# Fills, routing steps and the last gates put elsewhere in a two-layer graph and mixture-of-experts kernel

### Which function is being tuned?

```python
x = x + L0_gnn(layernorm(x), adj)   # scale * (adj @ x + beta * x) @ kernel + bias
x = x + L0_ffn(layernorm(x))        # top 2 of 8 by logits, softmax of the two, gelu experts
x = x + L1_gnn(layernorm(x), adj)   # where(adj < 1, exp(-(1/adj - 1)^2 / 0.5), 0) @ (x @ W + B)
x = x + L1_ffn(layernorm(x))        # top 2 of 8, softmax of the two, relu experts
# an expert: (act(x @ W1[e] + b1[e])) @ W2[e] + b2[e], with H = 256
```

### What does the change do?

Four things move; no arithmetic is added or taken away.

- The zero fills of `xs_d` take their zeros from the last result buffer (`yb[NY - 1]`, 1 KB for each partition) instead of `hT[1]` (2 KB). Fill 0 is issued behind the norms of the first half instead of at unit 28 of pass 0; fills 1 and 2 behind the first scatter instead of ahead of it. Each scatter waits for its own buffer's fill, and the first result to use that buffer (block 4) waits for all three.
- Beside the blocks of groups 0 and 2, the first two `add_graph` steps and `graph_rows` 1 and 2 come ahead of block 0, and the routing steps come one block sooner (group 1) or two (groups 3 and 4).
- Within pass 3 the routing of group 2 takes a step in every unit instead of every second: `choose` at 42 instead of 46, `place` at 44 instead of 48.
- `gates(4)` moves from block 10 of group 2 to block 2 of group 3.

```diff
         xT = [sb(f"xT{s}", [P, SL]) for s in range(2)]
         hT = [sb(f"hT{s}", [P, 2, SL]) for s in range(2)]
         yb = [sb(f"yb{s}", [P, 2, D]) for s in range(NY)]
+        zeros = yb[NY - 1][:, :, :].rearrange("p s d -> p (s d)")
         YL = [AG[:, s * BK * 2:(s + 1) * BK * 2].rearrange("p (k j d) -> p k j d", k=2, d=D) for s in range(2)]
         XL = [XNR[:, 4 * s:4 * s + 4, :] for s in range(2)]
         xTf = [sb(f"xTf{s}", [P, BK]) for s in range(2)]
...
         loaded = [sem(f"loaded{s}") for s in range(NS)]
         saved = [sem(f"saved{s}") for s in range(NS)]
         consts = sem("consts")
-        filled = sem("filled")
+        filled = [sem(f"filled{i}") for i in range(3)]
         kx_ready = sem("kx_ready")
         prod = sem("prod")
         diag = sem("diag")
...
                 ins = pool.memset(carry[nt][:, :, :], 1.0)
             ins.then_inc(consts, 1)
             power(CH0[2], CH[2], 2)
-            pool.memset(hT[1][:, :, :], 0.0).then_inc(consts, 1)
+            pool.memset(yb[NY - 1][:, :, :], 0.0).then_inc(consts, 1)
             pool.wait_ge(consts, 12)
             for nt in carry:
                 ins = pool.memset(carry[nt][:, :, 0:1], 0.0)
...
 
             def send_rows(g):
                 pool.wait_ge(slots_ready, g + 1)
-                if g < 2:
-                    pool.wait_ge(filled, 16 * 6)
+                pool.wait_ge(filled[BUF[g]], 16)
                 h = HALF_OF[g]
                 for k in range(2):
                     for j in range(FIRST[g], FIRST[g] + TILES[g]):
...
 
             def fill(i):
                 v = xs_d[i].rearrange("(p s) d -> p (s d)", p=P)
-                z = hT[1][:, :, :].rearrange("p c d -> p (c d)")
                 n = ROOM[i] * SL * D // P
-                w = n // BK * BK
-                pool.dma_start(v[:, 0:w].rearrange("p (c d) -> p c d", d=BK),
-                               z.unsqueeze(1).to_broadcast([P, w // BK, BK])).then_inc(filled, 16)
-                pool.dma_start(v[:, w:n], z[:, 0:n - w]).then_inc(filled, 16)
+                pool.dma_start(v.rearrange("p (c d) -> p c d", d=SL),
+                               zeros.unsqueeze(1).to_broadcast([P, n // SL, SL])).then_inc(filled[i], 16)
 
             pool.wait_ge(consts, 18)
             for dst, src in params:
                 pool.dma_start(dst, src).then_inc(params_in, 16)
-            pool.wait_ge(prod, T - 4)
-            fill(0)
             for q in range(NQ):
                 norm_power(FRONT[0], q)
+            fill(0)
+            gate_exp(0)
+            send_rows(0)
             fill(1)
             fill(2)
-            gate_exp(0)
-            send_rows(0)
             for q in range(NQ):
                 norm_power(FRONT[1], q)
             gate_exp(1)
...
                 dve.wait_ge(b2_in[n % NB], 16 * (n // NB + 1))
                 if n >= NY:
                     dve.wait_ge(y_sent[n % NY], 16 * (n // NY))
+                elif n == NY - 1:
+                    for i in range(3):
+                        dve.wait_ge(filled[i], 16)
                 nc.vector.tensor_tensor(yb[n % NY][:, :, :], bank[:, PY[n % 2], 0:SL].rearrange("p (s d) -> p s d", s=2),
                                         b2x[n % NB][:, :].unsqueeze(1).to_broadcast([P, 2, D]),
                                         ALU.add).then_inc(y_evac, 1)
...
                 if g in ROWS_BY_V:
                     rows_out(g, 0)
                     rows_out(g, 1)
+                if g in (0, 2):
+                    add_graph(HALF_OF[g] + 1, 0)
+                    add_graph(HALF_OF[g] + 1, 1)
                 for i in range(NBK[g]):
                     if g in ROWS_BY_V:
                         rows_out(g, i + 2)
...
 
             def beside_front(g, i):
                 h = HALF_OF[g] + 1
-                if 4 <= i < 8:
-                    logit_out(h, i - 4)
-                if i == 7 and h == 1:
+                if i < 2:
+                    add_graph(h, i + 2)
+                if i < 4:
+                    front_stats(h, i)
+                if 1 <= i < 5:
+                    normalise("F", h, i - 1)
+                if 3 <= i < 7:
+                    logit_out(h, i - 3)
+                if i == 6 and h == 1:
                     choose(1)
+                if i == 8 and h == 1:
+                    place(1)
+                    bias_rows(1)
+                    gates(1)
+                if i == 4 and h == 3:
+                    choose(3)
                 if i == 6 and h == 3:
-                    choose(3)
-                if i == 8 and h == 3:
                     place(3)
                     bias_rows(3)
                     gates(3)
                     choose(4)
-                if i < 4:
-                    add_graph(h, i)
-                if 1 <= i < 5:
-                    front_stats(h, i - 1)
-                if 2 <= i < 6:
-                    normalise("F", h, i - 2)
-                if i == 9 and h == 1:
-                    place(1)
-                    bias_rows(1)
-                    gates(1)
-                if i == 10 and h == 3:
+                if i == 8 and h == 3:
                     place(4)
                     bias_rows(4)
+
+            def beside_last(g, i):
+                if g == 3 and i == 2:
                     gates(4)
-
-            def beside_last(g, i):
                 if g == 3 and i in (8, 13):
                     combine_first(2, (i - 8) // 5)
                     combine_second(2, (i - 8) // 5)
...
                         columns_out("C", 1, (14, 17, 21, 25).index(i))
                     if i == 32:
                         evacuate(2)
-                    if i in (34, 36, 38, 40):
-                        add_graph(2, (i - 34) // 2)
-                        front_stats(2, (i - 34) // 2)
-                    if i in (35, 37, 39, 41):
-                        normalise("F", 2, (i - 35) // 2)
-                    if i in (37, 39, 41, 43):
-                        columns_out("F", 2, (i - 37) // 2)
-                    if i in (38, 40, 42, 44):
-                        logit_out(2, (i - 38) // 2)
-                    if i == 46:
+                    if i in (34, 35, 36, 37):
+                        add_graph(2, i - 34)
+                        front_stats(2, i - 34)
+                    if i in (35, 36, 37, 38):
+                        normalise("F", 2, i - 35)
+                    if i in (37, 38, 39, 40):
+                        columns_out("F", 2, i - 37)
+                    if i in (38, 39, 40, 41):
+                        logit_out(2, i - 38)
+                    if i == 42:
                         choose(2)
-                    if i == 48:
+                    if i == 44:
                         place(2)
                         bias_rows(2)
                         gates(2)
...
                 if b >= NBK[g]:
                     return
                 n = blk_no(g, b)
-                if n == 1:
-                    act.wait_ge(filled, 16 * 6)
                 if n >= 2:
                     act.wait_ge(down_done, n - 1)
                 act.wait_ge(up_done, 2 * n + 2)
...
                     extra(g, i)
 
             def beside_front(g, i):
-                if i in (3, 4, 5, 6):
-                    columns_out("F", HALF_OF[g] + 1, i - 3)
+                if i in (2, 3, 4, 5):
+                    columns_out("F", HALF_OF[g] + 1, i - 2)
 
             def beside_combine(g, i):
                 if i in (10, 15, 20):
...
                 if g in (0, 2):
                     pe.wait_ge(evac_v, 2 * (HALF_OF[g] + 2))
                     pe.wait_ge(evac_a, 2 * (HALF_OF[g] + 2))
+                    graph_rows(HALF_OF[g] + 1, 1)
                 now = expert_of(g, 0)
                 following = expert_of(g, 1)
                 up(g, 0)
+                if g in (0, 2):
+                    graph_rows(HALF_OF[g] + 1, 2)
                 for i in range(NBK[g]):
                     rows_in(g, i + 2)
                     up(g, i + 1)
...
 
             def beside_front(g, i):
                 h = HALF_OF[g] + 1
-                if i in (0, 1, 2):
-                    graph_rows(h, i + 1)
+                if i == 0:
+                    graph_rows(h, 3)
+                if i in (1, 2, 3, 4):
+                    turn("F", h, i - 1)
                 if i in (2, 3, 4, 5):
-                    turn("F", h, i - 2)
-                if i in (3, 4, 5, 6):
-                    logits(h, i - 3)
-                if i == 8 and h == 1:
+                    logits(h, i - 2)
+                if i == 7 and h == 1:
                     ranks(1)
+                if i == 5 and h == 3:
+                    ranks(3)
                 if i == 7 and h == 3:
-                    ranks(3)
-                if i == 9 and h == 3:
                     ranks(4)
 
             def beside_combine(g, i):
...
             pe.wait_ge(y_evac, 2 * NBLK)
             for i in range(T):
                 k = T + i
-                if k in (33, 35, 37, 39):
```

(13 more changed lines are left out.)

### Where does the old version spend its time?

The page is one execution under the profiler, slowest core; times in us unless marked ns, Lnnn a source line. Parts: engine busy times, 40 slices in busy tenths (PEclk is TensorE's granted clock), DMA queues, the critical chain, the costliest instruction groups (busy, mean ns, idle before and its releaser), DMA issues.

```text
span 891.9 us, 10527 instructions
## 1 busy us (share of the span) xinstructions
PE 739.0 (83%) x2824; PEld 444.6 (50%) x2824; DVE 522.1 (59%) x1070; ACT 514.2 (58%) x525; POOL 394.3 (44%) x334
## 2 busy tenths in 40 slices
PE   6999987999987865999689978779998783988950
PEld 2444443544457754884244433344433582876840
DVE  5465644295746511677799988799975363113331
ACT  0066761456774531456998999988798241444520
POOL 2500001148821577457688200020588217656564
PEclk9999998999999996999889989989999897889985
DMA  9999999945953564778657855547821243677761
GB/s 351 402 422 425 426 424 426 419 168 205 334 183 118 170 193 136 214 215 293 225 203 251 302 191 177 201 143 269 302 85 35 87 126 103 206 208 229 216 212 60
DMA packets 88073, 208.59 MB, mean 234 GB/s; under 512 B 13264, under 2 KB 63984, under 8 KB 71760
## 3 DMA queue, kind: packets, MB, share of 16 engines
q1 hardware_dynamic: 61632, 159.36, 50.8%
q0 software_dynamic: 10688, 25.09, 8.5%
q10 hardware_dynamic: 15696, 23.47, 7.7%
HBM read 165.93 MB, written 41.94 MB: 233 GB/s over the span
## 4 chain that ended last, share of the span: by engine, by line
PE 35%; DVE 15%; ACT 11%; POOL 11%; DMA 11%; issue 10%; SPq 5%; ACTq 1%; POOLq 0%; DVEq 0%
PE bank L1253 21%; POOL xs_d L487 8%; DMA slot<-in_adj_t 6%; PE bank L1366 5%; PE bank L1378 4%; ACT slot L1094 3%; ACT slot L1096 3%; ACT slot L1108 3%; DVE slot L616 3%; DVE slot L621 3%; POOL AG L504 2%; DMA w1x<-in_w1b 2%; PE bank L1312 2%; SPq L370 1%; SPq L373 1%
## 5 line engine op out<-in xcount | busy, mean ns | idle before, releaser
L1253 PE MATMUL bank<-slot,XS 128*128 128x512 f32 x1024 | 468.1, 615 | 22.4 <-ACT slot L1108 12.1
L1253 PEld LDWEIGHTS bank<-slot,XS 128*128 128x128 f32 x1024 | 198.7, 198 | 267.6 <-issue 235.7
L504 POOL DMA_INDIRECT AG<-ys_d,sli x128 | 161.6, 1263 | 70.0 <-issue 45.0
L1094 ACT ACTIVATE slot<-slot,tiny 128x2048 f32<-128x2048 f32 x64 | 127.6, 1994 | 112.7 <-DVE slot L616 112.7
L487 POOL DMA_INDIRECT xs_d<-XNR,sli x128 | 161.9, 1265 | 64.3 <-issue 37.4
L621 DVE SCALAR_TENSOR_TENSOR slot<-slot 128x2048 f32<-128x2048 f32 x64 | 146.4, 2287 | 39.7 <-ACT slot L1096 39.7
L616 DVE SCALAR_TENSOR_TENSOR slot<-slot 128x2048 f32<-128x2048 f32 x64 | 146.2, 2284 | 22.5 <-PE bank L1253 22.4
L1122 ACT ACTIVATE hT<-bank,b1s 128x256 f32<-128x256 f32 x198 | 83.1, 471 | 109.5 <-PE bank L1366 109.5
L440 POOL TENSOR_TENSOR rs<-ve,nhalf 128x4 f32<-128x4 f32 (+1 forms) x29 | 43.1, 1487 | 220.7 <-DVE ve L572 220.7
L1108 ACT ACTIVATE slot<-slot,minus 128x2048 f32<-128x2048 f32 x64 | 127.2, 1988 | 1.4 <-DVE slot L621 1.4
L1366 PE MATMUL bank<-xT,w1x 128*128 128x256 f32 x396 | 113.1, 411 | 13.8 <-DMA w1x<-in_w1b 7.4
(11 more groups left out here) (117 smaller groups left out, 365.3 us busy)
## 6 DMA issues: line engine op xcount, KB each, us to landing
slot<-in_adj_t SPq DMA_DIRECT2D x105, 1024.0 KB, 6.3
xb<-xs_d ACTq DMA_DIRECT2D x99, 128.0 KB
ys_d<-yb SPq DMA_DIRECT2D x99, 128.0 KB
sens_d<-slot ACTq DMA_DIRECT2D x10, 1024.0 KB, 9.6
slot<-sens_d SPq DMA_DIRECT2D x10, 1024.0 KB, 4.9
w1x<-in_w1b SPq DMA_DIRECT2D x53, 128.0 KB, 3.2
w1x<-in_w1a SPq DMA_DIRECT2D x46, 128.0 KB, 4.0
xs_d<-hT POOLq DMA_DIRECT2D x2, 2816.0 KB, 24.0
```

The lines of the kernel that those rows point to most:

```text
L504: pool.indirect_dma_start(out=YL[n % 2][:, k, j, :], out_offset=None, in_=ys_d[BUF[g]], in_offset=bass.IndirectOffsetOnAxis(ap=sli[h][:, k ...
L1094: nc.scalar.activation(v, v, ACT.Ln, bias=tiny[:, :]).then_inc(logged, 1)
L1253: ins = nc.tensor.matmul(bank[:, 4 * (p % 2) + b, :], XS[:, t, :], slots[s][:, b * BK:(b + 1) * BK], start=i == 0, stop=i == T - 1)
```

### What were the times without the change?

| | before |
|---|---|
| median of three runs (lowest, highest) | 896.66 us (893.27, 897.0) |
| profiled execution, its own time | 893.58 us |
| profiled execution, span | 891.9 us |
| PE, DVE, ACT, POOL busy | 739.0, 522.1, 514.2, 394.3 us |
| granted TensorE clock, mean | 0.927 |
| chain that ended last | PE 35%, DVE 15%, ACT 11%, POOL 11%, DMA 11%, issue 10% |
| fills `xs_d<-hT`, two of 2816 KB, issue to landing | 24.0 us (median) |
| fill `xs_d<-hT`, one of 1792 KB, issue to landing | 18.7 us |

### What was predicted before the run?

The prediction took a different engine to bound each stretch and added up what three tensor-engine waits give back: 6 + 3 + 4 + 12 - 3 = 22 us less, 874 us, range 863 to 886.

### Faster or slower?

Run time went down by 2.4%.

| | before | after |
|---|---|---|
| median (lowest, highest) | 894.96 us (893.24, 897.0) | 874.15 us (872.67, 874.78) |
| ratio of the times, 95% interval | | 0.9764 [0.9733, 0.9795] |
| profiled execution, span | 891.9 us | 873.1 us |
| PE, DVE, ACT, POOL busy | 739.0, 522.1, 514.2, 394.3 us | 726.7, 522.3, 514.3, 391.9 us |
| granted TensorE clock, mean | 0.927 | 0.938 |

The account below looks back on a forecast made before the run.

Parts of the forecast that it names:

- the gates of the last eight tiles: Among the expert blocks: VectorE's 11.9 us wait for a power and the tensor engine's 10.6 us go, some slow matmuls too: 12 us less.
- The first fill out of pass 1: First aggregation: a 2.9 MB fill, about 7 us of queue time, moves behind the norms, out of the adjacency loads: 6 us less.
- The other two fills beside the first blocks: First expert blocks: fills of 4.9 MB now run beside their loads, and the fifth result must wait: estimated 3 us back.
- the wait of the fifth result: First expert blocks: the fifth result must wait for the other two fills; part of the estimated 3 us back.
- The second routing a block sooner: Second half's routing: the tensor engine waits 15.6 us for scattered rows; routing ends one block of 3.1 us sooner: 3 us less.
- The third scatter off the path: Third scatter: routing four units sooner takes it off the path of ScalarE's last-sums copy and the row loads: only 4 us less.
- the last sensitivity units still end when they did: Third scatter: the end of the last sensitivity units was taken as unchanged, so the gain was put at only 4 us.
- the stall: Between sensitivity units: denser routing may make VectorE wait; stalling ScalarE's stream by 15 us was part of a 903 us slower case.

### Why was the prediction right, and where its terms missed?

The predicted 874 us were met (874.15 us), and the direction was right. The largest term, the gates, held. The terms for the first fill, for the other two fills and for the third scatter were off and cancelled in part, and what the second routing brought is not settled.

- **The main cause is the gates of the last eight tiles (forecast 12 us).** With the call that computes them moved to the next group and everything else as before, the kernel took 883.06 instead of 894.37 us: 11.3 us of the 20.8 us. Before, VectorE waited 11.9 us, in the middle of the expert blocks, for a power that GpSimd ran only behind a scatter of 16 transfers, and PE, which needed VectorE to free its result bank, stood 10.6 us. The gap between the two results around this wait fell from 17.3 to 4.8 us by the one moved call. This term was right, its slow matmuls too: four up matmuls took 1.91 us behind the wait and 1.03 us ahead of it. The granted clock was 0.50 of full speed behind the wait, the lower of its two levels (1.2 GHz), and 0.97 ahead of it. The Trainium skill, page "TensorE: Matmul & The Clock Gate", section "Part 1: The HAM clock gate", says that the default state of the engine is throttled and that activity releases it; this trace agrees, in the granted clock of 0.50 behind the wait and of 0.74 from 240 to 260 us after the change, where PE pauses at the start of the expert blocks.
- **The first fill out of pass 1 (forecast 6 us): mis-sized, it was worth 10 to 12.** The end of pass 1 came 12.7 us sooner, and with all fills put back it came at 254.4 us again. Two kernels that differ in the place of the first fill alone, with the other two fills ahead of the first scatter in both, took 878.57 and 868.97 us, 9.6 us apart. The forecast priced the fill's own 7 us of queue time, and VectorE's waits for adjacency loads did fall by about as much (14.3 us from 100 to 160 us before, 7.6 after). But PE, which waits for VectorE there, gained more: its idle time between 120 and 160 us fell by 8.2 us (9.7 to 1.4), and the low clock went with the hole (0.91 and 0.83 to 1.00). Behind its two waits the eight matmuls of a unit had taken 4.63 and 4.98 us instead of 3.60, and the graph rows 1.84 and 2.06 us instead of 1.05, together some 4 us. The size varies between executions: in the four kernels with the first fill moved, pass 1 ended between 241.1 and 243.7 us.
- **The other two fills beside the first blocks (forecast 3 us back): mis-sized at 5 to 8, and by another wait than named.** Between the end of pass 1 and the first result 19.5 us passed, instead of 11.7 to 11.8 in the two kernels whose other two fills run ahead of the first scatter: about 7.7 us given back. With only these two fills put ahead of the scatter the kernel took 868.97 us, 5.2 us less than with the change. The prediction named the wait of the fifth result, which uses the buffer with the zeros, for the fills. That wait did not show: the fifth result came 4.3 us after the fourth, as the fourth after the third. What waited was PE, for the row loads of the first two blocks (4.38 and 1.37 us), which had to share the DMA engines with the fills, and then it ran slowly after the pause (2.05 us for four matmuls against 1.10). The issue of the first four loads held ScalarE for 4.20 us instead of 1.78, too. The Trainium skill, page "DMA: Bandwidth & Descriptors", section "Queues, rings and completion order", says that each DMA engine takes turns between the queues that have work for it; the trace agrees, since rows issued on ScalarE's queue from 241.1 us on, behind both fills on GpSimd's, were there at 248.9 us, when neither fill had landed (about 251 and 257 us). Net of both, the placement of the fills is worth 4.4 us (878.57 us with all of them put back), not the forecast 3.
- **The second routing a block sooner (forecast 3 us): it came sooner, but what that brought is not settled.** With the steps beside the blocks put back, those of the second routing and of the last two, the kernel took 877.7 us, 3.5 us more, and 34.3 instead of 30.8 us passed from the first result to the end of the second routing. The intervals of the two times overlap, though, and in the profiled executions 2.6 us of the difference were there at the end of pass 1, ahead of all these steps; from there to the end of pass 2 the two kernels took 308.3 us (with the change) and 308.7 us. The 15.4 us for which PE waits for the second scatter stayed.
- **The third scatter off the path (forecast 4 us): about half of it.** The step that failed is "the last sensitivity units still end when they did". They ended 4 us later, measured from the end of pass 2. With a routing step in every unit, VectorE's routing steps waited 6.9 us for PE in pass 3, against 1.8 us with a step in every second unit, and ScalarE waited 20.6 us for VectorE instead of 13.5. The start of the experts gained 6 us. Putting the routing of pass 3 back cost 2.2 us (876.32 us), and this small difference is carried by the marks more than by the medians. The prediction named the stall as a risk and left it out of the sum.

Taken one by one, the parts add up to 11.3 + 4.4 + 3.5 + 2.2 = 21.4 us, against 20.8 us measured for all together; the last two are no larger than the spread of the times. That a sum of 22 us came so near is partly luck: by the times, 3.6 us too little for the first fill were offset by 2.2 us too little for what the other two gave back and by 1.8 us too much for the third scatter.

### What carries over to other kernels?

An in-order engine that serves the inner loop must not be given a step that waits for another engine's long queue: look for the single longest wait in the loop, follow it to what stands ahead of the releaser in its own engine's order, and move the call to where the releaser has long been done. Background transfers belong where the consumer of the queues has its data already; moving them out of one critical stretch into the next one's first loads gave more than half of the gain back here (7.7 of 12.7 us). And a hole of the tensor engine is priced with the slow matmuls that follow it, not by its idle time alone.

### What did the runs show of the hardware that was not expected?

The issue time of one scattered transfer on GpSimd went with what VectorE did. The timeline of GpSimd beside pass 3, with the change:

```profile
655.38 0.98 POOL L487 DMA_INDIRECT xs_d<-XNR,sli  x1 [0.30 <-issue]
656.66 1.94 POOL L487 DMA_INDIRECT xs_d<-XNR,sli  x1 [0.30 <-issue]
658.90 1.90 POOL L487 DMA_INDIRECT xs_d<-XNR,sli  x1 [0.30 <-issue]
661.11 0.98 POOL L487 DMA_INDIRECT xs_d<-XNR,sli  x1 [0.30 <-issue]
```

VectorE in the same stretch:

```profile
655.45 2.29 DVE L617 SCALAR_TENSOR_TENSOR slot<-slot 128x2048 f32<-128x2048 f32 x1 [1.23 <-ACT slot L1099]
657.66 2.28 DVE L612 SCALAR_TENSOR_TENSOR slot<-slot 128x2048 f32<-128x2048 f32 x1
661.18 2.29 DVE L617 SCALAR_TENSOR_TENSOR slot<-slot 128x2048 f32<-128x2048 f32 x1 [1.24 <-ACT slot L1099]
```

These operations read a tensor in SBUF on both inputs. The transfers begun beside the first two took 1.94 and 1.90 us, and each ended 0.86 us behind the operation beside which it began; the ones begun at 655.38 and 661.11 us, just ahead of an operation, took 0.98 us. The scatter of 32 transfers beside pass 3 took 62.6 us (618.9 to 681.5), and the one beside the expert blocks 40.8 us (292.4 to 333.2). The Trainium skill, page "SBUF — State Buffer", section "SBUF: two separate sides", says that VectorE and GpSimd hold one pair of ports in turns, each for a whole instruction, where VectorE reads two inputs from SBUF. The transfers' waiting in this trace agrees with it; that VectorE waits in its turn does not show, since its operations took 2.28 to 2.29 us throughout, and no run here took the VectorE work away to prove the cause.
